# A two-layer recurrent network with mixtures of experts: layer 0 as one group of blocks, layer 1's blocks in two packed stretches

## The chip, the cores and the metric

The kernel runs on one core of one Trainium2 chip. The metric is the device time of one execution in microseconds (us), lower is better. In what follows the engines have the profile's names: PE (TensorE, matmuls), PEld (its weight loads), DVE (VectorE), ACT (ScalarE), POOL (GpSimd) and SP (SyncE, which here only issues transfers).

## What is computed

The input is 8 sequences of 512 tokens of 128 values. Two layers follow one another, and each has the form x + s * silu(f), where s is a recurrent mixer of the normalised x and f a mixture of experts:

```python
xn = layernorm(x)
# layer 0: s from a decayed running sum of the tokens before
prev_t = sum over u < t of d**(t-1-u) * xn_u
v_in, r_in = mixes of xn and prev
s = sigmoid(r_in @ Wr.T) * (v_in @ Wv.T @ Wo.T)
# f: a shared MLP for every token, and 2 of 8 expert MLPs (128 -> 512 -> 128, relu)
x = x + s * silu(shared + routed)
xn = layernorm(x)
# layer 1: a selective scan, 16 states for each of the 128 channels
h = exp(dt_t * A) * h + (dt_t * x_t) * B_t      # 16 h per channel
y_t = sum over the 16 states of h * C_t
s = y @ Wout.T + bout
# f: 2 of 8 expert MLPs (gelu), then a layernorm
x = x + s * silu(layernorm(routed))
```

## The kernel before

**Blocks.** A token's two experts are found by routing. Its normalised row is written by an indirect transfer (POOL, `scatter`) into the region of each of its experts in `rows_in`. The rows of an expert are then worked through in blocks of 256 rows. A block needs its rows and the 578 KB of its expert's weights (`fetch`, on SP), two transposes (`turn` on PE, copied out by `take_rows` on ACT), eight products to the 512 hidden values (`up` in two halves, PE, into PH), the activation (`hidden`, ACT), eight products back in two halves (`down`, PE, into the only bank PY), the addition of the bias (`take`, DVE, into one of two buffers `yb`), and the store into `rows_out` (`keep`, on SP). Later each token's two results are collected by indirect transfers (POOL, `gather`), eight for a sequence. Since the counts are known only at run time, a group gets as many blocks as it can need at most: the rows of 4 sequences (two "pairs") are a group, 23 blocks, and there are two groups for each layer, 92 blocks. The shared MLP of layer 0 is 16 more units of the same form with fixed weights. Blocks and shared units together are the 108 `UNITS` of `units()` (L14), numbered in the order in which they run.

**States.** Layer 1's scan is run as 128 "states" t = 16 b + n, one for each sequence b and state n. For a state, ACT makes `abar`, the exponentials over the 512 tokens (`decays`, L805), PE spreads B and C over the partitions (`spread_b`, L607, and `spread_c`, L615, two products each), DVE multiplies (`state_in`, L1209), scans along the tokens (`state_scan`, L1215) and multiplies by C (`state_out`, L1223), and POOL adds the result to y (`sum_state`, L958). There are four buffers for the scan's result, two banks PB and one PC.

**Order.** `plan()` (L29 to 204) makes one list of stages, `PLAN`, and each engine walks it and issues its own part, in that order; semaphores join them. So what stands behind what on each engine is fixed by the list. `half()` (L44) puts one half of the next unit's up, the take of the unit before, one half of the down of the unit before, the turn one unit ahead and the fetch two ahead. The list begins with a prelude: routing of pairs 0 and 1, their 32 scatters, layer 0's first group with the routing and scatters of pairs 2 and 3 and the mixers (`mix`, `r_in`, `v_in`) between its blocks, the gathers of sequence 0, and sequence 0's way to layer 1's input (`weigh_a`, `weigh_b`, `tanh`, `x1`, `power1`, `nmr1`, `xn1`, `x1T`, `dt`, `soft`, `set`). Then comes the loop over the 128 states. In each stand the `abar` to be made ahead (one at a time up to state 44, then batches of 4 and 8, since exponential and gelu need different tables of ACT), the spread of B for the next state, the scan, as many halves of units as are due (`due`, L179 to 185: layer 0's second group by state 46, layer 1's first group over states 47 to 82, its second over 83 to 118), the spread of C, and what `extra` holds for this state: `put` (L123) places there the chains of the other sequences into layer 1, layer 1's routing and scatters, `project`, and the gathers and last stages (`chain2`) of the first sequences. A tail after the loop finishes the last four sequences with a gather of each in turn.

Queues: SP issues `fetch`, `keep` (L423), `x_load`, `x_store`, `load`, the zero rows (`open`) and the results. The kernel's small products all use one bank GM, handed from stage to stage in the list's order.

## Time and profile before

| | us |
|---|---|
| median of 3 runs | 1017.37 (1009.21 to 1020.21) |
| the profiled execution, its own time | 1013.43 |
| its span, first to last instruction | 1011.6 |
| PE busy in the span | 743.1 (73%) |
| PEld busy | 623.7 (62%) |
| DVE busy | 611.6 (60%) |
| ACT busy | 477.5 (47%) |
| POOL busy | 438.2 (43%) |

The mean granted clock of TensorE in that execution was 0.857 of full speed. Busy shares are averages over stages that are very different: the prelude ends and scan 0 starts at 314 us, the last scan ends near 940, and what follows is the tail. The rows of a timeline give the start, the duration, the engine, the source line, the operation, its output and input with their shapes, how many instructions the row holds, and in brackets how long the engine was idle before and what ended that.

### The profile page before, as it was taken

The page shows a single profiled execution, that of the slowest core. Times are in us where ns is not written, and L with a number is a line of the kernel's source. Part 1 is how long each engine was busy: PE and PEld are TensorE (multiplying, and loading weights), DVE is VectorE, ACT ScalarE, POOL GpSimd, SP SyncE. Part 2 cuts the span into 40 slices and gives each one's busy share as a digit, 9 for nine tenths or more (in the row PEclk, how much of TensorE's full clock was granted, in tenths as well). Part 3 has the DMA queues.
Part 4 walks back from the last instruction along what each step waited for, and adds up shares of the span by engine and source line. Part 5 has one row for each costly group of instructions (what it writes and reads, how often), then busy time and mean ns, then how long its engine had stood idle before and what let it go on. Part 6 is the DMA issues. An engine that isn't in the chain of part 4 may idle for free.

```text
span 1011.6 us, 13929 instructions
## 1 busy us (share of the span) xinstructions
PE 743.1 (73%) x3956; PEld 623.7 (62%) x3956; DVE 611.6 (60%) x1411; ACT 477.5 (47%) x989; POOL 438.2 (43%) x405
## 2 busy tenths in 40 slices
PE   3956897967657979987898688796788868597200
PEld 2845886956645857876687566675677657575100
DVE  5245413222437997888676868795558657777343
ACT  1241543423355475554666375654456465651022
POOL 2461143333035457473237372566346445223771
PEclk9867997987679899999999799998989778897555
DMA  8133274652032143343445343444335344321121
GB/s 266 39 113 109 69 224 133 216 165 58 0 116 80 53 143 129 117 143 101 131 141 162 120 122 117 133 140 132 116 113 164 108 132 134 112 84 37 39 66 41
DMA packets 81474, 116.83 MB, mean 115 GB/s; under 512 B 10868, under 2 KB 65397, under 8 KB 81398
## 3 DMA queue, kind: packets, MB, share of 16 engines
q1 hardware_dynamic: 72194, 98.89, 31.5%
q0 software_dynamic: 8192, 16.79, 5.2%
q8 instruction: 32, 0.52, 0.2%
q10 hardware_dynamic: 1012, 0.25, 0.1%
q14 instruction: 44, 0.36, 0.1%
...
## 4 chain that ended last, share of the span: by engine, by line
PE 39%; DVE 22%; issue 13%; ACT 11%; POOL 10%; SPq 2%; DMA 2%; DVEq 0%; POOLq 0%; ACTq 0%
PE PY L582 12%; PE PH L572 10%; POOL xin L954 3%; ACT abar L813 3%; POOL rows_in L932 3%; PE GX L498 2%; PE GM L554 2%; DVE hb L1220 2%; DVE hb L1230 2%; POOL y L965 2%; DVE PB L1213 2%; POOL abar L954 2%; PE PC L604 2%; PE PB L604 1%; PE PC L605 1%
## 5 line engine op out<-in xcount | busy, mean ns | idle before, releaser
L582 PEld LDWEIGHTS PY<-wst,hid 128*128 128x128 f32 x1472 | 209.9, 209 | 83.4 <-ACT hid L732 41.6
L582 PE MATMUL PY<-wst,hid 128*128 128x128 f32 x1472 | 214.9, 293 | 62.8 <-DVE yb L1157 36.5
L965 POOL TENSOR_TENSOR y<-y,hb 128x512 f32<-128x512 f32 x120 | 153.5, 1279 | 226.6 <-DVE hb L1230 225.2
L732 ACT ACTIVATE hid<-PH,wst 128x256 f32<-128x256 f32 x368 | 153.2, 470 | 147.2 <-PE PH L572 145.4
L572 PE MATMUL PH<-xgT,wst 128*128 128x256 f32 x736 | 207.3, 407 | 7.7 <-ACT xgT L718 6.8
L932 POOL DMA_INDIRECT rows_in<-xr,slot x128 | 127.9, 999 | 133.3 <-issue 65.4
L572 PEld LDWEIGHTS PH<-xgT,wst 128*128 128x128 f32 x736 | 146.0, 207 | 33.5 <-issue 8.4
L1220 DVE TENSOR_TENSOR_SCAN hb<-abar,PB 128x512 f32<-128x512 f32 x128 | 155.3, 1213 | 1.1
L1157 DVE TENSOR_TENSOR yb<-PY,wst 128x256 f32<-128x256 f32 x92 | 38.8, 422 | 147.4 <-PE PY L582 146.9
L954 POOL DMA_INDIRECT xin<-rows_out,yslot x96 | 94.9, 989 | 48.9 <-issue 45.8
L1230 DVE TENSOR_TENSOR hb<-hb,PC 128x512 f32<-128x512 f32 x120 | 79.6, 664 | 29.6 <-PE PC L605 29.6
L604 PE MATMUL PC<-bch,pick 128*128 128x512 f32 x128 | 65.9, 514 | 30.5 <-DVE hb L1230 28.6
L604 PE MATMUL PB<-bch,pick 128*128 128x512 f32 x128 | 72.3, 565 | 0.0
L732 ACT ACTIVATE hid<-PH,sw 128x256 f32<-128x256 f32 x64 | 26.8, 469 | 61.3 <-PE PH L572 61.3
L498 PE MATMUL GX<-ident,xg 128*128 128x128 f32 x184 | 39.0, 297 | 20.9 <-DMA xg<-rows_in 20.9
L605 PE MATMUL PB<-bcl,pick 128*128 128x512 f32 x128 | 54.3, 424 | 0.0
L605 PE MATMUL PC<-bcl,pick 128*128 128x512 f32 x128 | 53.5, 418 | 0.0
L582 PEld LDWEIGHTS PY<-sw,hid 128*128 128x128 f32 x256 | 40.4, 229 | 19.1 <-issue 13.6
L582 PE MATMUL PY<-sw,hid 128*128 128x128 f32 x256 | 41.3, 314 | 14.5 <-DVE sy L1157 14.5
L954 POOL DMA_INDIRECT abar<-rows_out,yslot x32 | 32.8, 1025 | 42.2 <-DMA rows_out<-yb 23.2
L604 PEld LDWEIGHTS PC<-bch,pick 128*128 128x128 f32 x128 | 26.3, 205 | 38.5 <-DVE hb L1230 35.6
L1213 DVE TENSOR_TENSOR PB<-tr,PB 128x512 f32<-128x512 f32 x64 | 44.1, 690 | 9.2 <-PE PB L605 8.7
...
## 6 DMA issues: line engine op xcount, KB each, us to landing
...
rows_in<-xr,slot POOLq DMA_INDIRECT x128
...
```

What stands on the lines that cost most here:

```text
L498: last = pe.transpose(bank[:, j * P:(j + 1) * P], src[:, j0 + j, :], ident[:, :])
L572: last = pe.matmul(PH[h][:, i * BLOCK:(i + 1) * BLOCK], w_first(w, 2 * h + i), x, start=True, stop=True)
L582: last = pe.matmul(PY[:, j * P:(j + 1) * P], hid[m % 2][c][:, j * P:(j + 1) * P], w_second(w, c), start=c == 0, stop=c == C - 1)
L604: pe.matmul(bank[:, :], pick[:, n % HALF, :], bch[:, s, :], start=True, stop=False)
L605: pe.matmul(bank[:, :], pick[:, n % HALF, :], bcl[:, s, :], start=False, stop=True).then_inc(done, 1)
L732: last = act.activation(hid[m % 2][c][:, :], PH[h][:, i * BLOCK:(i + 1) * BLOCK], ACT.Relu if layer0(m) or m not in ORD else ACT.Gelu, bia ...
L932: pool.indirect_dma_start(xg_row[:, :], bass.IndirectOffsetOnAxis(ap=slot[layer][:, p, at:at + 1], axis=0), rows_of[:, c, :], None).then_i ...
L954: pool.indirect_dma_start(yt[i][:, k, c, :], None, yg_row[o][:, :], bass.IndirectOffsetOnAxis(ap=yslot[layer][:, p, at:at + 1], axis=0)).t ...
L965: pool.tensor_tensor(y[b % 2][:, :], y[b % 2][:, :], hb[t % HST][:, :], ALU.add).then_inc(y_sum, 1)
L1213: dve.tensor_tensor(PB[t % 2][:, :], u[b % 2][:, :], PB[t % 2][:, :], ALU.mult).then_inc(bx_made, 1)
L1220: dve.tensor_tensor_scan(hb[t % HST][:, :], abar[:, t % AST, :], PB[t % 2][:, :], 0.0, ALU.mult, ALU.add).then_inc(scan_made, 1)
L1230: dve.tensor_tensor(out[:, :], hb[t % HST][:, :], PC[:, :], ALU.mult).then_inc(m_made, 1)
```

## The change

Layer 0 becomes one group: all four pairs are scattered in the prelude (64 indirect transfers), with the mixers of sequences 0 to 5 and eight shared units ordered between the scatters, and its 39 blocks then run in a row. Layer 1 keeps two groups of 23 blocks, so that there are 85 blocks and 101 units. Six of the eight shared units that are left run before state 0, two in states 0 to 3.

In the state loop the number of halves for each state stands in the string `PACE`; a 2 is a whole unit. With the times of `AT` and `clash()`, which moves a stage later where GM would be taken twice, the scatters of layer 1's pair 0 stand at states 11 to 14, of pair 1 at 23 to 26, of pair 2 at 52 to 55 and of pair 3 at 62 to 65. The packed stretches are states 29 to 48 (20 blocks) and 66 to 91 (26 blocks, the first three of the earlier group); no blocks stand between and after. `half()` now puts both halves of an up together, and both of the down of the unit before; the take comes a unit later. `begin` sets how far fetches and turns may run ahead. B is spread two states ahead. The exponentials are made eight at a time from state 4 on (at 36, 44, 68, 76 and 84 within the packed stretches). The first stages of the gathers of sequences 4 to 7 stand at states 22, 28, 34 and 40. The last four sequences' gathers stand at states 113 to 129, 16 scans before the end, and only what is left after state 127 stands behind the loop.

`keep` (one unit late), `x_load`, `x_store` and `load` go from SP's queue to ACT's. There are four `yb` instead of two, eight `x1T` instead of four, a semaphore of its own for odd and for even pairs' scatters, and 3 transfers that zero spare rows instead of 28. `mix` is split in two stages.

```diff
+PAIRS = [[0, 1, 2, 3], [], [0, 1], [2, 3]]
...
+BLOCKS = [(len(p) * 2 * S * K - E) // BLOCK + E if p else 0 for p in PAIRS]
...
-    for g in range(GROUPS):
-        out += [("shared", b, h) for b in range(g * GB, (g + 1) * GB) for h in range(2)]
-        out += [("block", g, k) for k in range(NB)]
-    for g in range(GROUPS):
-        out += [("block", GROUPS + g, k) for k in range(NB)]
+    for o in range(4):
+        if o < 2:
+            out += [("shared", *divmod(i, 2)) for i in (range(LEAD) if o == 0 else range(LEAD, 2 * B))]
+        out += [("block", o, k) for k in range(BLOCKS[o])]
...
+AT = {
+    "gather0": [22, 28, 34, 40],
+    "chain": [2, 5, 28, 34, 40, 46],
+    "route1": [4, 9, 40, 52],
+    "dt": [11, 24, 40, 56, 72, 88, 104],
+    "gather1": [76, 80, 86, 92, 113, 117, 121, 126],
+    "chain2": [82, 86, 92, 98, 117, 122, 126, 130],
+    "single": 4,
+}
+PACE = "1" * 8 + "0" * 16 + "2" * 25 + "0" * 17 + "2" * 27 + "0" * 40
...
+    def down(upto):
+        while downs[0] < upto:
+            out.append(("down", *divmod(downs[0], 2)))
+            downs[0] += 1
+
+    def ahead(m):
+        for at_most, done, stage in ((m + 2, fetched_to, "fetch"), (m + 1, turned_to, "turn")):
+            while done[0] <= min(at_most, limit[0] - 1):
+                if done[0] in ORD:
+                    out.append((stage, done[0]))
+                done[0] += 1
+
     def half():
 
         m, h = divmod(at[0], 2)
-        if m < len(UNITS):
-            out.append(("up", m, h))
+        if m == limit[0]:
+            take(m - 1)
+            down(2 * m)
+            return False
         if h == 0:
+            ahead(m - 1)
+            out.extend((("up", m, 0), ("up", m, 1)))
             take(m - 1)
-        if 0 <= m - 1 < len(UNITS):
-            out.append(("down", m - 1, h))
-        if h == 0 and m + 1 in ORD:
-            out.append(("turn", m + 1))
-        if h == 0 and m + 2 in ORD:
-            out.append(("fetch", m + 2))
+            ahead(m)
+        else:
+            down(2 * m)
         at[0] += 1
+        return True
...
+    def begin(o):
+        limit[0] = ENDS[o] + (2 * B - LEAD if o == 0 else 0)
+        ahead(at[0] // 2)
...
+    halves(1)
+    for stages in (
+            [*mix(0), *scatters(0, 1)[0:3]], [("r_in", 0), ("stats", 3), ("power", 3)], [("v_in", 0), *scatters(0, 1)[3:]],
+            [*mix(1)], [("xT", 2), ("rows", 2), ("nT", 4)], [("nT", 5), ("r_in", 1)], [("logits", 2)], [("route", 2), ("v_in", 1)],
+            [("rank", 0, 2), ("place", 0, 2), *scatters(0, 2), ("xT", 3)], [("norm", 2), *mix(2)], [("r_in", 2)],
+            [("v_in", 2), ("rows", 3), ("nT", 6)], [("nT", 7), *mix(3)], [("logits", 3), ("route", 3)]):
+        go(*stages)
+        halves(1)
+    upto(2 * LEAD)
+    go(("rank", 0, 3), ("place", 0, 3), *scatters(0, 3), ("open", 0, 0), ("r_in", 3), ("v_in", 3), ("xT", 4), *mix(4), ("xT", 5),
+       ("r_in", 4), ("norm", 3), ("v_in", 4), *mix(5), ("xT", 6), ("r_in", 5))
+    begin(0)
+    for stages in ([("v_in", 5), ("xT", 7), *mix(6)], [("r_in", 6)], [("v_in", 6)], [*mix(7)], [("r_in", 7)], [("v_in", 7)],
+                   [("weight", 0), ("yslot", 0, 0)], [("weight", 1)], [("weight", 2)], [("weight", 3)]):
+        go(*stages)
+        halves(2)
+    upto(2 * ENDS[0])
     halves(2)
-    go(("open", 0, 0), *mixer(0)[0:6])
+    take(ENDS[0])
+
+    go(*gathers(0, 0), *gathers(0, 1), ("x_load", 0), ("x_load", 1))
+    halves(6)
...
+    def clash():
+        held = None
+        for t in sorted(extra):
+            for s in extra[t]:
+                if s == held:
+                    held = None
+                elif s[0] in GM_STAGES:
+                    if held:
+                        return True
+                    held = (GM_HELD[s[0]], *s[1:]) if s[0] in GM_HELD else None
+        return False
...
+    t = 0
+    for p in range(NP):
+        t = put(max(AT["route1"][p], turned[2 * p + 1], t - 3), [[("logits1", p)], [("route1", p)], [("gate", p)]])
+        t = put(t, [[("weight1", p), ("rank", 1, p)], [("place", 1, p)]])
+        t = put(t, [scatters(1, p)[2 * i:2 * i + 2] for i in range(4)])
+        for g in range(2):
+            if p == PAIRS[2 + g][-1]:
+                put(t - 4, [[("open", 1, g)]])
+                put(t, [[("yslot", 1, g)], [("begin", 2 + g)]])
...
+    made = 4
     for t in range(B * NS):
         b, n = divmod(t, NS)
-        if t + 4 < single:
-            go(("abar", t + 4, t + 5))
-        elif t == single - 4:
-            go(("abar", single, single + 4))
-        elif t == single:
-            go(("abar", single + 4, single + 8))
-        elif t >= single and n == 4:
-            go(("abar", b * NS + 8, b * NS + 16))
-        elif t >= single and n == 15 and b + 1 < B:
-            go(("abar", (b + 1) * NS, (b + 1) * NS + 8))
-        if t + 1 < B * NS:
-            go(("spread_b", t + 1))
-        take(at[0] // 2 - 1)
+        known = NS * sum(s[0] == "dtu" for s in out)
+        if t < AT["single"]:
+            end = min(t + 5, known)
+        elif t + 5 > made or t % 8 == 4:
+            end = min(made // 8 * 8 + 8, known, t + 12)
+        else:
+            end = made
+        if end > made:
+            go(("abar", made, end))
+            made = end
+        take(downs[0] // 2)
         go(("scan", t))
         if t > 0:
             go(("m", t - 1), ("sum", t - 1))
-        if t < 47:
-            due = base + (one - base) * (t + 1) // 47
-        elif t < 83:
-            due = one + 2 * NB * (t - 46) // 36
-        else:
-            due = one + 2 * NB + 2 * NB * (t - 82) // 36
-        upto(min(due, 2 * len(UNITS) + 2))
+        halves(int(PACE[t]))
+        if at[0] == 2 * limit[0]:
+            half()
         go(("spread_c", t))
+        if t + 2 < B * NS:
+            go(("spread_b", t + 2))
         if t + 1 < B * NS:
             go(("bx", t + 1))
-        go(*extra.get(t, ()))
+        for s in extra.get(t, ()):
+            if s[0] == "begin":
+                begin(s[1])
+            else:
+                go(s)
...
-        def keep(m):
-            _, o, k = UNITS[m]
-            q = ORD[m]
-            sp.wait_ge(y_made, m + 1)
-            sp.dma_start(yg_d[o][k], yb[q % 2][:, :, :].rearrange("p j d -> p (j d)")).then_inc(y_out[q % 2], 16)
-
-        def x_load(b):
-            if b >= 2:
-                sp.wait_ge(x1_out[b % 2], 16 * (b // 2))
-                sp.wait_ge(xn1_made, b - 1)
-            sp.dma_start(xres[b % 2][:, :, :], x_tok[b]).then_inc(xres_in[b % 2], 16)
-
-        def x_store(b):
-            sp.wait_ge(x1_made, b + 1)
-            sp.dma_start(x1_tok[b], xres[b % 2][:, :, :]).then_inc(x1_out[b % 2], 16)
...
+        def keep(m):
+            o, q = UNITS[m][1], ORD[m]
+            act.wait_ge(y_made, m + 1)
+            act.dma_start(yg_d[o][UNITS[m][2]], yb[q % YST][:, :, :].rearrange("p j d -> p (j d)")).then_inc(y_out[q % YST], 16)
```

## Rows read from the trace of the kernel before

**Rows 1.** Windows: start:end, length, busy PE, PEld, DVE, ACT, POOL, clock, DMA, GB/s

```profile
118.00:222.00 104.00, 88.76 (x577) 81.17 (x575) 28.60 (x148) 43.18 (x101) 34.07 (x33) 0.92 0.58 179
314.00:413.00 99.00, 85.08 (x461) 70.77 (x460) 88.16 (x208) 58.55 (x121) 51.84 (x47) 0.93 0.35 107
314.00:941.00 627.00, 509.01 (x2656) 419.21 (x2654) 474.04 (x903) 344.41 (x685) 301.06 (x270) 0.90 0.38 119
712.00:920.00 208.00, 164.00 (x831) 135.84 (x829) 139.57 (x230) 116.71 (x231) 82.84 (x74) 0.88 0.38 118
920.00:941.00 21.00, 13.77 (x42) 8.22 (x40) 19.91 (x26) 0.00 (x0) 13.53 (x12) 0.76 0.14 41
```

**Rows 2.** Table of waits, DVE: line, released by: us in total, times, longest

```profile
DVE yb L1157 <- PE PY L582: 146.9, 53, 9.9
```

**Rows 3.** Timeline of DVE, prelude, blocks alone: start, duration, instruction, idle before

```profile
140.96 0.42 DVE L1157 TENSOR_TENSOR yb<-PY,wst 128x256 f32<-128x256 f32 x1 [3.31 <-PE PY L582]
144.69 0.43 DVE L1157 TENSOR_TENSOR yb<-PY,wst 128x256 f32<-128x256 f32 x1 [3.31 <-PE PY L582]
```

**Rows 4.** Timeline of DVE, states with no block: scan to scan

```profile
928.61 1.22 DVE L1220 TENSOR_TENSOR_SCAN hb<-abar,PB 128x512 f32<-128x512 f32 x1
931.05 1.22 DVE L1220 TENSOR_TENSOR_SCAN hb<-abar,PB 128x512 f32<-128x512 f32 x1
```

**Rows 5.** Waits of SP's queue, and one store issued by it

```profile
SPq L427 <- DVE yb L1157: 401.8, 84, 13.9
718.21 0.43 SPq L427 DMA_DIRECT2D rows_out<-yb  x1
```

**Rows 6.** Timeline of POOL, prelude: first and last of 32 scatters, one power

```profile
32.91 1.19 POOL L932 DMA_INDIRECT rows_in<-xr,slot  x1 [18.34 <-DVE slot L1094]
80.59 0.97 POOL L932 DMA_INDIRECT rows_in<-xr,slot  x1 [0.30 <-issue]
106.07 2.93 POOL L908 TENSOR_TENSOR rstdp<-varp,half 128x16 f32<-128x16 f32 x1 [24.51 <-DVE varp L1013]
```

**Rows 7.** Timeline, last scatter of layer 1, first up products after it

```profile
713.76 0.96 POOL L932 DMA_INDIRECT rows_in<-xr,slot  x1 [0.30 <-issue]
719.90 1.91 PE L572 MATMUL PH<-xgT,wst 128*128 128x256 f32 x4
```

**Rows 8.** Timeline of PE, a mixer's product in the prelude

```profile
91.49 1.13 PE L554 MATMUL GM<-wa,vin 128*128 128x128 f32 x8 [0.78 <-ACT tr L740]
```

**Rows 9.** Timeline, last take of group 0 (DVE), first gather (POOL)

```profile
234.96 0.42 DVE L1157 TENSOR_TENSOR yb<-PY,wst 128x256 f32<-128x256 f32 x1 [3.09 <-PE PY L582]
237.95 0.98 POOL L954 DMA_INDIRECT abar<-rows_out,yslot  x1 [23.20 <-DMA rows_out<-yb]
```

**Rows 10.** Timeline of DVE: normalisation of sequence 0, scan 0, scan 22

```profile
290.71 0.16 DVE L1193 SCALAR_TENSOR_TENSOR nmr<-mv,rstd 128x4 f32<-128x4 f32 x1 [0.83 <-POOL rstd L914]
314.31 1.21 DVE L1220 TENSOR_TENSOR_SCAN hb<-abar,PB 128x512 f32<-128x512 f32 x1
413.05 1.21 DVE L1220 TENSOR_TENSOR_SCAN hb<-abar,PB 128x512 f32<-128x512 f32 x1
```

**Rows 11.** Page's costliest groups: the sum of a state on POOL

```profile
L965 POOL TENSOR_TENSOR y<-y,hb 128x512 f32<-128x512 f32 x120 | 153.5, 1279 | 226.6 <-DVE hb L1230 225.2
```

**Rows 12.** Timeline of PE: spreads of a state, and up products of a block

```profile
921.08 0.39 PE L604 MATMUL PB<-bch,pick 128*128 128x512 f32 x1
921.31 0.40 PE L605 MATMUL PB<-bcl,pick 128*128 128x512 f32 x1
137.03 1.03 PE L572 MATMUL PH<-xgT,wst 128*128 128x256 f32 x4
```

**Rows 13.** Timeline of ACT: a batch of eight abar, the table load behind

```profile
812.46 5.01 ACT L813 ACTIVATE abar<-dif,aneg 128x512 f32<-128x512 f32 x8
817.48 1.28 ACT L732 ACT_TABLE_LOAD   x1
```

**Rows 14.** Timeline of POOL: last gather of the tail

```profile
990.43 0.95 POOL L954 DMA_INDIRECT abar<-rows_out,yslot  x1 [3.13 <-issue]
```

366 lines of the change are left out of this document (183 added, 183 removed).

## The prediction

> **What bounds the kernel now.** I read first the busy time of each engine by stretch. From scan 0 at 314 to 941 us PE is busy 509 of 627 us (81%) and DVE 474 (76%) [rows 1]: neither is full, because stretches with different limits are averaged. In 314 to 413 (states 0 to 21) DVE is busy 88 of 99 us and PE 85; in 712 to 920, where the last group's 23 blocks are spread over 36 states, PE 164 of 208 (79%), DVE 140, and nothing is full: a wait sets the pace. The table of waits names it: DVE waited 146.9 us at the take (L1157) for the down product [rows 2], though the adding is 0.42 us. A block in the state loop pays a round trip up, ACT, down, take. In the prelude the same round trip is pipelined: takes lie 3.73 us apart while nothing else is there [rows 3]. And a state with no block costs 2.43 us from scan to scan [rows 4], although the granted TensorE clock was 0.76 around them [rows 1]. So blocks and states each have a known price alone; the question is what a state with a whole block costs. SP stood 401.8 us at L427, the store of a block's rows [rows 5], and everything behind it in SP's order stood with it.
>
> **The change part by part**, as times in the span of the profiled execution.
>
> (a) *64 scatters before the first block.* POOL issued 32 from 32.91 to 80.59, so 47.7/31 = 1.54 each; plain spacing is nearer 1.3, every eighth costs more. I take 1.50. Two power operations of 2.93 [rows 6] now stand between them. 32.9 + 64 x 1.50 + 5.9 = 134.8. From the last scatter's issue to the first up product it took 719.90 - 713.76 = 6.1 us before [rows 7]: first up near 140. Routing of pairs 2 and 3 must keep pace with POOL; if it is late the term grows, at 1.3 a scatter it is 13 us smaller. The mixers 0 to 5 and eight shared units lie under these 107 us and are costed at nothing, since POOL's row of scatters covers them; without that cover a mixer product costs 1.13 [rows 8].
>
> (b) *39 blocks in a row instead of 23 + 23 with their padding.* 39 x 3.73 = 145.5, and six mixer products x 1.13 = 7: last take near 292. The bounds are 3.73 [rows 3] and the 104 us stretch from 118 to 222, where PE was busy only 88.8 [rows 1].
>
> (c) *To scan 0.* Last take to first gather was 237.95 - 234.96 = 3.0 [rows 9]; one shared unit of 3.7 comes between, so 299. Sixteen gathers x 1.5 = 24 now stand in POOL's order ahead of the power that the normalisation needs (before, eight): 323. From that normalisation to scan 0 it was 314.31 - 290.71 = 23.6 [rows 10], the same chain: **scan 0 at 347**, 33 later than before. That is the price; what follows must pay it back.
>
> (d) *States 0 to 21* have no blocks now save four shared halves' worth. DVE had 88.16 us of work there [rows 1], 3.4 of it the eight takes that go. 84.8 at the share DVE reached when it was the bound, 19.91/21 = 0.948 [rows 1], is 89.4 (before 413.05 - 314.31 = 98.7, [rows 10]): state 22 at 436.
>
> (e) *POOL ahead of the first packed state.* At states 22 to 26 the plan puts 8 gathers and 16 scatters on POOL, and the first block's fetch on SP waits for the last. 24 x 1.5 + 4 sums x 1.28 [rows 11] + 6.1 [rows 7] = 47: up at 483. The states between are hidden in it, since PE's order puts the spread behind the up.
>
> (f) *20 packed states (29 to 48).* PE bound: a block 3.73 + four spreads of 0.235 [rows 12] = 0.94 + the other products. The last comes from 314 to 941: 509 less 72 units x 3.73 less 128 x 0.94 leaves 120, or 0.94 a state; that busy time was at a mean clock of 0.90, scaled to full it is 458, leaving 0.54. So a packed state is 5.21 to 5.61, I take 5.41: 108. The waits of [rows 2] go, because up, down and take of one unit now lie in three states. The abar batch on ACT is 5.01 with two table loads of 1.28 [rows 13], 7.6 in one piece, against 5.41 with about 2 of it spoken for: 0 to 4.1 late, I take 2 each, two batches. State 49 at 595.
>
> (g) *States 49 to 61, none packed.* 13 x 3.66 to 4.07; 3.66 is (474 - 30 of takes)/128/0.948 [rows 1], 4.07 is 89.4/22. I take 3.85, 50. Sixteen scatters in four states cost POOL 29 where DVE needs 15; four buffers hide part, I take 8 of 0 to 15: 653.
>
> (h) *Second bubble*, states 62 to 68: 16 x 1.5 + 8 x 1.28 + 6.1 = 40: 693. (i) *23 packed states* x 5.41 = 124, and 2 more batches: 128, so 821. (j) *21 states without blocks* (92 to 112) x 3.66 = 77: 898. (k) *The tail* is POOL's: 32 gathers x 1.5 + 16 sums x 1.28 + 3 = 72, last gather near 970. Before, 1011.6 - 990.43 = 21.2 [rows 14] passed from the last gather to the end: 991. With the 1.85 that lie around the span, **993 us** against 1013.4 for the profiled execution (which is 0.4% under the median of the runs, 1017.4).
>
> **Moving keep, x_load, x_store and load from SP to ACT's queue** I cost at nothing: SP's waits at L427 leave with them, an issue there was 0.43 us [rows 5], and 85 of them are 37 us spread over ACT, busy 344 of 627 us [rows 1]. Behind a keep on ACT now stand the hidden activations; it comes one unit late, so the take it waits for is done. If not, each late keep holds up PE too; that is in rival D. The shorter queue lets fetches start sooner (a gain I do not count). Fewer units (101 for 108) are already in the sums.
>
> **The rivals.**
>
> *B, more gain.* Packed states at 5.21 (-9) and half of both bubbles hidden, since gathers and scatters overlap DVE's states (-22): about 962. For it: the waits of [rows 2] are the largest on DVE. Against: POOL's order is fixed by the plan.
>
> *C, no change.* Mixers, stores on ACT and weight transfers share the stretch of the 39 blocks, and PE reaches there the share that it had from 118 to 222, 88.8/104 = 85% [rows 1]: a block 4.37 instead of 3.73, 39 x 0.64 = 25: 1018. For it: that stretch was of the same kind. Against: the takes at 3.73 [rows 3] had no mixer beside them, and most of mine will have none.
>
> *D, slower.* A packed state waits as states did from 712 to 920: PE at 164/208 = 79% makes 5.61 into 7.1 us. 43 x 1.7 = 73: 1066. It decides from a pace of 5.41 + 20.4/43 = 5.88 on. For it: all engines' orders are in one list, DVE carries 2.43 + 0.42 us of a packed state, and POOL one sum and up to two transfers, 1.3 to 4.3. Against: with takes and spreads a state ahead, no result is needed in the state that makes it.
>
> *E, the clock.* After the 5 us stall at 719 the four up matmuls took 1.91 us, 1.03 at full clock [rows 7, 12]. So work after a stall is dearer: at half clock a block's 3.73 is 7.5, 3.8 more. If each of seven stalls (five batches, two bubbles) leaves one cold block, 27: 1020. The page "TensorE: Matmul & The Clock Gate" of the Trainium skill, section "HAM oscillation — how this bites in real kernels", says that a kernel whose bursts are parted by waits keeps falling back to the lower clock; by that rule the change, which parts packed from empty stretches, would end at that time. This trace agrees that the clock falls after a stall (0.76 from 920 to 941, [rows 1]); against it, the states at the low clock kept 2.43 us [rows 4], so outside packed stretches the clock costs nothing.
>
> **How the numbers follow.** My sum (970 to 1005 within its own bounds of bubbles, batches and pace) gets 0.45, B 0.15, C 0.17, D 0.18, E 0.05. A measurement of this kernel can tell about 1% from no change. Faster by more: all but a little of A, and B, 0.58; within 1%: most of C and E, 0.19; slower: D and the ends of C and E, 0.23. The range 950 to 1035 leaves out the worst of D and the best of B, under 2 in 10.
>
> **What would show it.** Right: first up at 140, scan 0 near 347, takes 3.73 apart over 39 blocks, scans of packed states 5.2 to 5.6 apart with PE over 90% busy, two PE gaps of 40 us or so before states 29 and 69, DVE's wait at L1157 nearly gone, POOL the last engine in the tail. Wrong: scan to scan near 7 with waits at hid or PY (D), takes about 4.4 apart in the prelude (C), gaps under 20 us (B), the granted clock under 0.8 in a packed stretch (E), or a scan 0 past 360 because slots came late.

## The result and the profile after

The change makes the kernel slower: 1044.04 us in the median of 4 runs (1038.68 to 1047.65) against 1016.5 (1009.21 to 1020.21) for the kernel before, a ratio of 1.0276 (1.0203 to 1.0349). The forecast was 993 us and faster.

| | before | after |
|---|---|---|
| median of the runs, us | 1016.5 | 1044.04 |
| span of the profiled execution | 1011.6 | 1041.7 |
| scan 0 | 314.3 | 346.6 |
| scan 0 to scan 127 | 624.1 | 658.5 |
| scan 127 to the end | 73.2 | 36.5 |
| PE busy | 743.1 | 739.4 |
| mean granted clock | 0.857 | 0.799 |

The rows of the scans say where it went. The prelude costs 32.3 more, as foreseen, and the tail gives 36.7 back. But the loop over the states, out of which about 23 units went (by the up products of PE behind scan 0: 70 units before, 47 after), takes 34.5 longer instead of becoming shorter. That is the thing to be explained.

The changed kernel by stretch (start:end, length, busy us of PE, PEld, DVE, ACT and POOL with counts, granted clock, DMA share, GB/s), cut near the scans where a stage of the prediction begins or ends. A bubble is a stretch in which PE waits for POOL's transfers before the blocks can begin. The rows are the 39 blocks, states 0 to 21, the first bubble up to the first packed up product, the first packed stretch, states 49 to 61, the second packed stretch, states 92 to 111, and states 112 to 126:

```profile
140.00:300.00 160.00, 156.71 (x1071) 145.00 (x1072) 34.91 (x86) 84.34 (x204) 0.00 (x0) 0.97 0.67 207
346.64:450.30 103.66, 67.54 (x246) 47.15 (x246) 84.71 (x199) 41.44 (x78) 46.48 (x41) 0.74 0.08 26
450.30:503.04 52.74, 17.74 (x40) 10.46 (x41) 35.03 (x63) 12.05 (x21) 37.94 (x37) 0.58 0.27 86
503.04:622.50 119.46, 106.89 (x630) 91.62 (x630) 80.12 (x169) 74.72 (x164) 45.07 (x41) 0.94 0.54 166
622.50:685.60 63.10, 43.31 (x130) 30.14 (x129) 48.76 (x105) 21.33 (x35) 32.16 (x29) 0.64 0.06 23
...
727.85:871.28 143.43, 126.64 (x733) 107.97 (x731) 84.86 (x143) 85.08 (x181) 53.80 (x48) 0.94 0.47 144
871.28:946.00 74.72, 42.02 (x97) 22.86 (x98) 68.89 (x111) 30.32 (x55) 33.32 (x29) 0.66 0.12 32
946.00:1005.17 59.17, 29.39 (x75) 16.35 (x74) 51.15 (x80) 14.45 (x29) 41.33 (x39) 0.64 0.14 35
```

The reader sees two kinds of rows. The stretch of the 39 blocks is full (PE 156.7 of 160, clock 0.97), as in [rows 3] and unlike the 118 to 222 of [rows 1]. The two packed stretches are nearly full on PE, but not quite: 12.6 and 16.8 us of them are idle at a clock of 0.94. And the states without blocks, which alone had cost 2.43 us [rows 4], cost 4.7 (states 0 to 21, the first four of which still hold two shared units), 4.9 (49 to 61), 3.7 (92 to 111) and 3.9 (112 to 126).

The takes of the blocks in the prelude, the normalisation of sequence 0 and scan 0, on DVE:

```profile
288.80 0.42 DVE L1221 TENSOR_TENSOR yb<-PY,wst 128x256 f32<-128x256 f32 x1 [3.31 <-PE PY L611]
292.54 0.42 DVE L1221 TENSOR_TENSOR yb<-PY,wst 128x256 f32<-128x256 f32 x1 [3.31 <-PE PY L611]
299.56 0.42 DVE L1221 TENSOR_TENSOR yb<-PY,wst 128x256 f32<-128x256 f32 x1 [3.09 <-PE PY L611]
...
327.98 0.16 DVE L1257 SCALAR_TENSOR_TENSOR nmr<-mv,rstd 128x4 f32<-128x4 f32 x1 [4.37 <-POOL rstd L973]
...
346.64 1.21 DVE L1284 TENSOR_TENSOR_SCAN hb<-abar,PB 128x512 f32<-128x512 f32 x1
```

Blocks alone still come 3.7 us apart (the last two rows are two blocks apart), and scan 0 stands at 346.64 where the forecast had 347. From the table of waits of the whole execution (line, released by: us, times, longest), with the last line from the kernel before:

```profile
DVE yb L1221 <- PE PY L611: 206.0, 65, 10.3
PE PC L633 <- DVE hb L1294: 137.3, 56, 9.6
PE PH L601 <- ACT xgT L769: 22.3, 6, 6.7
PE PH L572 <- ACT xgT L718: 6.8, 4, 2.3
```

The wait of [rows 2] did not shrink, it grew from 146.9 to 206.0. 107.3 of it lies ahead of scan 0, where DVE has little else to do and is not the bound; in packed states it shows where PE came late, not why. The third line says more: PE itself stood 22.3 us, in six places, for the copy of a turn on ACT, where the kernel before had 6.8 in four. Four of the six (18.2 us) stand behind a batch of exponentials, the other two (2.1 and 2.0) behind a table switch for another function (L842).

One such place, in state 76. ACT:

```profile
769.81 1.28 ACT L863 ACT_TABLE_LOAD   x1
...
771.74 4.39 ACT L863 ACTIVATE abar<-vin,aneg 128x512 f32<-128x512 f32 x7
776.14 1.28 ACT L783 ACT_TABLE_LOAD   x1
777.44 0.47 ACT L783 ACTIVATE hid<-PH,wst 128x256 f32<-128x256 f32 x1
777.81 1.19 ACT L783 ACTIVATE hid<-PH,wst 128x256 f32<-128x256 f32 x3
778.88 0.40 ACT L769 ACTIVATE xgT<-GX 128x256 f32<-128x256 f32 x1
```

PE in the same time:

```profile
773.42 0.39 PE L634 MATMUL PB<-bcl,pick 128*128 128x512 f32 x1
779.38 3.73 PE L601 MATMUL PH<-xgT,wst 128*128 128x256 f32 x8 [5.56 <-ACT xgT L769]
...
783.16 1.95 PE L611 MATMUL PY<-wst,hid 128*128 128x128 f32 x16
```

And DVE's scans, first scans 70 and 71, in the same stretch with no batch near, then scans 77 and 78:

```profile
737.87 1.21 DVE L1284 TENSOR_TENSOR_SCAN hb<-abar,PB 128x512 f32<-128x512 f32 x1
...
742.53 1.21 DVE L1284 TENSOR_TENSOR_SCAN hb<-abar,PB 128x512 f32<-128x512 f32 x1
```

```profile
773.27 1.21 DVE L1284 TENSOR_TENSOR_SCAN hb<-abar,PB 128x512 f32<-128x512 f32 x1
...
785.50 1.21 DVE L1284 TENSOR_TENSOR_SCAN hb<-abar,PB 128x512 f32<-128x512 f32 x1
```

A packed state takes 4.66 us where nothing is in its way (that is a block's 3.73 and four spreads' 0.94). Here ACT loads the exponential's table at 769.81, makes eight `abar`, loads the other table and only then makes the hidden values of the unit whose up product is long done, and behind them the copy `xgT` that the next up product needs (778.88). PE had run out of work at 773.8, waited 5.56, and its next up products came at the lower clock: 3.73 instead of 1.89 us, with a granted clock of 0.52 over them. The sixteen down products behind them were fast again (1.95 us, clock 1.00). From scan to scan that is 12.23 instead of 4.66: **here the batch of 7.6 us cost 7.6 us.** Over the two packed stretches PE waited 25.8 us for ACT, these 22.3 for the copy and 3.5 for hidden values behind the batch at state 68, and the first up products behind the five batches took 17.1 us together where five at the full clock take 9.5.

### The profile page after: what moved, and what is told of

It is laid out like the page before. It is cut to its first block, busy times and chain, and to the rows that moved or that the text cites. A ratio compares the mean times of both kernels' runs of the same rounds, so it can differ in the third digit from the quotient of the medians.

```text
span 1041.7 us, 13299 instructions
## 1 busy us (share of the span) xinstructions
PE 739.4 (71%) x3772; PEld 596.0 (57%) x3772; DVE 614.4 (59%) x1383; ACT 447.3 (43%) x947; POOL 436.6 (42%) x405
## 4 chain that ended last, share of the span: by engine, by line
PE 37%; POOL 20%; issue 18%; DVE 14%; ACT 8%; DMA 2%; ACTq 1%; SPq 1%; DVEq 0%; POOLq 0%
PE PY L611 13%; PE PH L601 13%; POOL rows_in L991 10%; POOL y L1024 4%; ACT abar L863 3%; POOL abar L1013 3%; DVE hb L1284 2%; DVE hb L1294 2%; POOL xin L1013 2%; PE GX L526 2%; DVE PB L1277 1%; PE PC L633 1%; PE GM L630 1%; DVE st L1057 1%; PE PB L633 1%
## 5 line engine op out<-in xcount | busy, mean ns | idle before, releaser
L783 ACT ACTIVATE hid<-PH,wst 128x256 f32<-128x256 f32 x340 | 140.8, 471 | 122.7 <-PE PH L601 121.0
L601 PE MATMUL PH<-xgT,wst 128*128 128x256 f32 x680 | 172.7, 400 | 26.1 <-ACT xgT L769 22.3
L633 PE MATMUL PC<-bch,pick 128*128 128x512 f32 x128 | 81.5, 637 | 138.3 <-DVE hb L1294 137.3
L611 PE MATMUL PY<-wst,hid 128*128 128x128 f32 x1360 | 167.8, 277 | 2.4 <-DVE yb L1221 2.4
L611 PEld LDWEIGHTS PY<-wst,hid 128*128 128x128 f32 x1360 | 160.7, 194 | 3.9 <-issue 2.3
L991 POOL DMA_INDIRECT rows_in<-xr,slot x128 | 127.9, 1000 | 82.9 <-issue 64.6
L601 PEld LDWEIGHTS PH<-xgT,wst 128*128 128x128 f32 x680 | 132.1, 201 | 52.8 <-issue 35.5
L1284 DVE TENSOR_TENSOR_SCAN hb<-abar,PB 128x512 f32<-128x512 f32 x128 | 155.3, 1213 | 11.3 <-POOL y L1024 10.3
L1221 DVE TENSOR_TENSOR yb<-PY,wst 128x256 f32<-128x256 f32 x85 | 35.9, 423 | 206.1 <-PE PY L611 206.0
L1013 POOL DMA_INDIRECT xin<-rows_out,yslot x96 | 92.9, 968 | 57.2 <-issue 54.9
L1013 POOL DMA_INDIRECT abar<-rows_out,yslot x32 | 32.3, 1009 | 184.6 <-DMA rows_out<-yb 167.6
L633 PE MATMUL PB<-bch,pick 128*128 128x512 f32 x128 | 63.0, 492 | 2.1 <-DVE hb L1284 2.1
L634 PE MATMUL PC<-bcl,pick 128*128 128x512 f32 x128 | 62.9, 491 | 0.0
L853 ACT ACTIVATE bch<-GM 128x512 fp32r<-128x512 f32 x32 | 19.0, 593 | 97.1 <-PE GM L630 97.0
L526 PEld LDWEIGHTS GX<-ident,xg 128*128 128x128 f32 x170 | 24.4, 147 | 44.3 <-DMA xg<-rows_in 35.7
L611 PE MATMUL PY<-sw,hid 128*128 128x128 f32 x256 | 37.1, 306 | 16.9 <-DVE sy L1221 16.9
```

What stands on the lines that cost most here:

```text
L526: last = pe.transpose(bank[:, j * P:(j + 1) * P], src[:, j0 + j, :], ident[:, :])
L601: last = pe.matmul(PH[h][:, i * BLOCK:(i + 1) * BLOCK], w_first(w, 2 * h + i), x, start=True, stop=True)
L611: last = pe.matmul(PY[:, j * P:(j + 1) * P], hid[m % 2][c][:, j * P:(j + 1) * P], w_second(w, c), start=c == 0, stop=c == C - 1)
L633: pe.matmul(bank[:, :], pick[:, n % HALF, :], bch[:, s, :], start=True, stop=False)
L634: pe.matmul(bank[:, :], pick[:, n % HALF, :], bcl[:, s, :], start=False, stop=True).then_inc(done, 1)
L783: last = act.activation(hid[m % 2][c][:, :], PH[h][:, i * BLOCK:(i + 1) * BLOCK], ACT.Relu if layer0(m) or m not in ORD else ACT.Gelu, bia ...
```

## The experiments

Each is the changed kernel with the edit shown. The prelude is the same in nearly all of them, and yet scan 0 fell between 343.7 and 349.6 in their profiled executions; so a few us of a total are not to be read. Stages are steadier: states 112 to 126 and the tail took 59.2 to 59.7 and 36.5 or 36.6 in all kernels that leave blocks and spreads there alone and the batches in their place. But scan 0 to 22 comes in two forms that no edit explains: in e1, e2, e5, e7, e9 and e11 DVE waits 2.7 us for a shared unit's product and 0.5 for a product of the routing, in the changed kernel, e4, e6, e8, e10 and e12 0.2 and nothing. Two kernels are to be compared there only within one form. The stages, from scan to scan, in the profiled executions:

| us | to scan 0 | 0-22 | 22-29 | 29-49 | 49-62 | 62-69 | 69-92 | 92-112 | 112-127 | to the end |
|---|---|---|---|---|---|---|---|---|---|---|
| before | 314.3 | 98.7 | 28.2 | 79.5 | 72.7 | 44.4 | 129.0 | 112.2 | 59.3 | 73.2 |
| after | 346.6 | 103.7 | 36.8 | 135.4 | 63.1 | 42.2 | 143.4 | 74.7 | 59.2 | 36.5 |
| e1_spread | 345.8 | 105.4 | 37.1 | 113.3 | 71.3 | 46.2 | 101.3 | 83.2 | 66.1 | 36.5 |
| e2_batch_late | 348.9 | 105.4 | 37.1 | 130.7 | 62.8 | 44.0 | 138.3 | 76.5 | 60.5 | 36.5 |
| e3_warm | 346.7 | 106.6 | 36.9 | 135.8 | 64.1 | 43.6 | 140.1 | 88.1 | 62.5 | 35.2 |
| e4_keep_sp | 345.1 | 102.6 | 37.1 | 133.7 | 61.7 | 42.8 | 143.5 | 74.8 | 59.2 | 36.5 |
| e5_gather_early | 343.7 | 105.4 | 35.1 | 132.5 | 62.6 | 42.5 | 143.4 | 74.8 | 59.3 | 36.5 |
| e6_no_batch | 346.7 | 103.7 | 37.1 | 123.1 | 60.8 | 42.5 | 123.2 | 74.8 | 59.5 | 36.6 |
| e7_single | 349.6 | 102.1 | 37.1 | 136.6 | 63.2 | 42.5 | 143.5 | 74.8 | 59.4 | 36.5 |
| e8_all | 346.3 | 93.4 | 40.3 | 108.0 | 66.6 | 45.2 | 102.0 | 84.5 | 65.9 | 36.5 |
| e9_scatter_single | 349.3 | 97.4 | 37.0 | 138.9 | 61.7 | 43.0 | 144.3 | 75.5 | 59.7 | 36.5 |
| e10_spread_no_batch | 345.8 | 102.9 | 37.1 | 111.9 | 66.1 | 45.4 | 95.5 | 84.4 | 65.7 | 36.5 |
| e11_all_early | 348.9 | 97.3 | 38.5 | 116.7 | 65.4 | 33.3 | 108.5 | 80.6 | 65.8 | 36.5 |
| e12_best | 345.2 | 93.4 | 37.1 | 117.4 | 62.3 | 33.6 | 106.4 | 83.2 | 65.9 | 36.5 |

**The packing undone: e1_spread.**

```diff
-PACE = "1" * 8 + "0" * 16 + "2" * 25 + "0" * 17 + "2" * 27 + "0" * 40
+PACE = "1" * 8 + "0" * 21 + "1" * 30 + "2" * 8 + "0" * 2 + "1" * 42 + "2" * 2 + "0" * 20
```

> One edit: PACE is stretched, so that group 2's 23 blocks lie over states 29 to 66 (half a block a state in 30 of them) and group 3's over 69 to 112; all else as in the changed kernel. Theory 'empty states are not cheap' (states 49 to 61 and 92 to 111 cost 4.9 and 3.7 us with no block in them, since DVE and the small chains set their pace): a state with half a block costs about 4.4, so that states 29 to 112 take 84 x 4.4 = 370 us instead of 443 from the first packed up product to scan 112, total 40 to 75 us shorter. Rival 'packing itself is sound, only the batches of exponentials and the two bubbles cost': the spread states wait as those of the kernel before did from 712 to 920 (5.8 us a state with 0.64 of a block, so about 5.2 here), 84 x 5.2 = 437, total within 10 us of the changed kernel.

1008.19 us, ratio to the kernel before 0.994 (0.9887 to 0.9993). Scan 29 to 112 fell from 458.9 to 415.3, 5.0 us a state. So without the packing the change is about even with the kernel before: it is the packed form that made it slower, through what e6 and e10 take apart. The two stretches of the new form by busy time (as above):

```profile
488.20:672.78 184.58, 143.85 (x709) 117.80 (x710) 132.19 (x279) 99.03 (x196) 89.38 (x81) 0.83 0.38 117
718.95:903.50 184.55, 152.81 (x775) 123.60 (x774) 158.56 (x249) 123.73 (x239) 88.61 (x78) 0.93 0.39 118
```

DVE is busy 72% and 86% here and PE 78% and 83%. Neither is full, but the blocks now lie in states that would have cost 3.7 to 4.9 us without them. 36 us shorter is just under the theory's 40 to 75 and far from the rival's 10; but the 5.0 us a state are nearer the rival's 5.2 than the theory's 4.4, so a state with half a block was not as cheap as the theory had it.

**What a batch costs: e6_no_batch.**

```diff
             for t in range(first, end):
...
+                if first >= 40 and t < end - 1:
+                    continue
-                act.activation(abar[...], dt[...], ACT.Exp, scale=aneg[...]).then_inc(abar_made, 1)
+                i = act.activation(abar[...], dt[...], ACT.Identity if first >= 40 else ACT.Exp,
+                                   scale=0.0 if first >= 40 else aneg[...])
+                i.then_inc(abar_made, end - first if first >= 40 else 1)
```

> Leaves out most of the exponentials from state 40 on: ACT makes one of each batch, with an operation that needs no other table, so the scans there run on other values; every other instruction and wait stays. It measures what the batches cost in and after the packed stretches. Theory 'each batch exposes nearly all of its 7.6 us, since the blocks' buffers let PE run only one unit ahead': the five batches within packed states (and three in empty states) cost 5 x 6 to 7.5, total 28 to 40 us shorter, and packed states without a chain all near 4.7. Rival 'other waits take their place' (dt and set chains, DVE): less than 15 shorter.

1008.94 us, ratio 0.9995 (0.9949 to 1.004). Of the 33.8 us of span, 12.3 fall between scans 29 and 49 (two batches) and 20.2 between 69 and 92 (three), 6.2 and 6.7 each; all other stages moved by 2.3 or less. The two packed stretches, from first up product or scan to scan:

```profile
503.00:610.58 107.58, 104.72 (x631) 90.83 (x632) 79.62 (x168) 60.67 (x146) 45.57 (x41) 0.97 0.60 187
713.90:837.12 123.22, 119.28 (x733) 103.11 (x731) 84.28 (x142) 66.62 (x155) 53.95 (x48) 1.00 0.54 167
```

PE is 97% busy at a clock of 0.97 and 1.00, so without batches a packed stretch is bound by PE, and the pace is the 5.4 of the forecast: 107.6/20 = 5.38 and 123.2/23 = 5.36. PE's wait for the copy of a turn, 22.3 us in the changed kernel, is nearly gone; what is left are the two waits that are not behind a batch:

```profile
PE PH L601 <- ACT xgT L769: 4.2, 2, 2.2
```

So 21.6 of PE's 25.8 us of waiting for ACT were the batches', and with the 7.6 by which the first products behind them were dearer that is 29.2 of the 32.5 us by which the two stages became shorter.

**The batch behind the blocks: e2_batch_late.**

```diff
-        if end > made:
-            go(("abar", made, end))
-            made = end
         take(downs[0] // 2)
         go(("scan", t))
...
         if at[0] == 2 * limit[0]:
             half()
+        if end > made:
+            go(("abar", made, end))
+            made = end
         go(("spread_c", t))
```

> One edit: the batch of exponentials stands behind the state's blocks in the list instead of ahead of them, so that ACT makes the hidden values and the copy of the next turn first. Theory 'the batch holds up the copy of the turn' (PE idle 5.6 and 6.7 us before the up product, then up products at half clock, 3.4 to 3.7 instead of 1.9, so 7.5 for each of five batches): one state's slack of 4.7 us is won for each, PE waits about 2.5 instead, total 15 to 25 us shorter, and the gap from scan 77 to 78 falls from 12.2 to 7 or 8. Rival 'the batch is ACT work that has to be waited for wherever it stands': the wait moves one state on, total within 5 us.

1037.92 us, ratio 1.0197 (1.0152 to 1.0243). The two packed stages became 4.7 and 5.1 us shorter, 2 for each batch in the mean (0.8 to 4.9, read from scan to scan). The rival was nearer: the long gap moved one state on, from scans 77 and 78 (12.2) to 78 and 79 (11.0). PE can be only one unit ahead of ACT (two banks PH and two sets of `hid`), ACT has some 2.4 us of a packed state free (4.66 less four activations of 0.47 and a copy of 0.4), and 7.6 do not fit into that.

**Both: e10_spread_no_batch** is e1's PACE with e6's edit.

> The stretched PACE of e1_spread, and most of the exponentials from state 40 on left out as in e6_no_batch (the scans there run on other values). In the packed form leaving them out was worth 33.8 us of span. Theory 'with half a block a state ACT and PE have room, so that the batches are mostly hidden, and that is what stretching won': scan 49 to 112 is at most 10 us shorter than the 302 of e1_spread, total 996 to 1008. Rival 'the batches cost the same there, and stretching won by using DVE's time in the empty states': 25 to 35 shorter than e1_spread, total 973 to 983.

993.33 us, ratio 0.9833 (0.978 to 0.9886); span 991.3, 14.8 less than e1_spread. It lies between the two theories, nearer the first (scan 49 to 112 was 10.6 shorter, 291.4 against 302.0): in the stretched form the batches still cost 15 of the 34 us. So the 36 us that stretching won are of two kinds. The batches became cheaper by 34 - 15 = 19, and stretching alone, without batches in either form (e6 against e10), won 15.6 in the medians. That these 15.6 come from blocks lying in states that DVE and the chains make long anyway is how I read the busy times of e1; no run tried it by itself.

**The low clock: e3_warm.**

```diff
-        def spread(n, s, bank, done):
+        def spread(n, s, bank, done, t):
+            for _ in range(2 if PACE[t] == "0" else 0):
+                pe.matmul(bank[:, :], pick[...], bch[:, s, :], start=True, stop=False)
+                pe.matmul(bank[:, :], pick[...], bcl[:, s, :], start=False, stop=True)
```

> One edit: in states whose PACE is 0, PE makes each spread three times over instead of once (the same values), so that it is busier there; it leaves nothing out. Theory 'the low clock makes the empty states long' (granted clock 0.58 to 0.75 there, logits 3.4 us and a spread 0.63): the granted clock rises to 0.85 or more, states 8 to 28 and 49 to 61 become 10% shorter, first packed up products take 1.9, total 10 to 25 us shorter. Rival 'DVE and order set the empty states': no shorter in spite of the higher clock, or longer by up to 82 x 0.9 = 74 us where the spread is in the chain.

1065.96 us, ratio 1.0494 (1.0457 to 1.053). Its states 0 to 21, 49 to 61 and 92 to 111:

```profile
346.69:453.30 106.61, 88.78 (x360) 68.37 (x360) 84.08 (x198) 41.45 (x78) 47.47 (x42) 0.82 0.08 26
625.93:690.05 64.12, 54.15 (x232) 41.04 (x231) 48.13 (x104) 21.36 (x35) 32.04 (x29) 0.92 0.07 23
873.80:961.87 88.07, 67.44 (x248) 48.97 (x249) 69.72 (x112) 31.27 (x56) 33.92 (x29) 0.90 0.10 27
```

The clock rose from 0.74, 0.64 and 0.66 to 0.82, 0.92 and 0.90, and the stages took 106.6, 64.1 and 88.1 instead of 103.7, 63.1 and 74.7. Keeping the clock up in this way does not pay, and where the spread is in the chain (92 to 111) the added products cost 13.4 us. Whether the low clock by itself makes these states longer stays open, since the run changes two things. In states 0 to 21 DVE now stood 8.7 us for the tripled spreads, which the changed kernel does not have:

```profile
DVE PB L1280 <- PE PB L637: 6.3, 9, 1.4
DVE hb L1297 <- PE PC L637: 2.4, 3, 1.3
```

In states 49 to 61 it stood 9.2 us for the spreads (2.1 in the changed kernel), while its waits for the routing's products and ACT's copies fell from 10.7 to 5.9. A gain from the clock can lie in the second and be eaten up by the first.

**The stores' queue: e4_keep_sp** issues `keep` on SP again.

```diff
-            act.wait_ge(y_made, m + 1)
-            act.dma_start(yg_d[o][UNITS[m][2]], yb[q % YST]...).then_inc(y_out[q % YST], 16)
+            sp.wait_ge(y_made, m + 1)
+            sp.dma_start(yg_d[o][UNITS[m][2]], yb[q % YST]...).then_inc(y_out[q % YST], 16)
```

> One edit: the stores of blocks' rows (keep) go back from ACT's queue to SP's, at the same places in the list; x_load, x_store and load stay on ACT. My prediction's theory 'costs nothing on either': within 5 us of the changed kernel. Rival 'a store on ACT's queue holds up the hidden values': total 10 to 30 us shorter, and the copy of the turn on ACT comes earlier in every packed state. Third possibility, fetches stand behind the stores on SP: longer by about 1 us a block, 40 us.

1041.36 us, ratio 1.0267 (1.0214 to 1.032), every stage within 2 us. The store costs nothing that the runs can tell on either queue.

**States 0 to 21 and the first bubble: e5, e7, e9.** DVE's idle stretches of the changed kernel between scans 0 and 22, each with what ended it (idle us and releaser in brackets):

```profile
409.14 0.69 DVE L1271 TENSOR_TENSOR bcl<-GM,bch 128x512 fp32r<-128x512 f32 x1 [4.27 <-ACT bch L853]
...
422.25 1.22 DVE L1284 TENSOR_TENSOR_SCAN hb<-abar,PB 128x512 f32<-128x512 f32 x1 [0.88 <-POOL y L1024]
...
430.01 1.22 DVE L1284 TENSOR_TENSOR_SCAN hb<-abar,PB 128x512 f32<-128x512 f32 x1 [3.99 <-POOL y L1024]
...
437.19 0.23 DVE L1133 TENSOR_TENSOR key<-GM,cols 128x64 f32<-128x64 f32 x1 [1.87 <-PE GM L558]
...
450.14 0.17 DVE L1140 TENSOR_SCALAR wgt<-th 128x8 f32<-128x8 f32 x1 [4.64 <-ACT th L869]
```

These five are 15.7 of DVE's 18.9 idle us: behind ACT, behind POOL's sums, behind PE. And the first bubble, POOL from scan 22 on, then PE:

```profile
453.59 0.98 POOL L1013 DMA_INDIRECT xin<-rows_out,yslot  x1
...
466.58 1.01 POOL L991 DMA_INDIRECT rows_in<-xr,slot  x1 [0.30 <-issue]
...
492.51 0.97 POOL L991 DMA_INDIRECT rows_in<-xr,slot  x1 [0.30 <-issue]
```

```profile
498.50 0.69 PE L526 MATMUL GX<-ident,xg 128*128 128x128 f32 x2 [11.66 <-DMA xg<-rows_in]
...
503.04 3.60 PE L601 MATMUL PH<-xgT,wst 128*128 128x256 f32 x8
```

The gathers (L1013) and the scatters (L991) follow one another on POOL. Six us after the last issue the first block's turn runs (before, 6.1 passed to the up product itself, [rows 7]), but then the up product waits 4.5 more: `begin` lets two turns go ahead of it, and the rows of the second land at 502.5.

```diff
 e5_gather_early
-    "gather0": [22, 28, 34, 40],
+    "gather0": [18, 28, 34, 40],
 e7_single
-    "single": 4,
+    "single": 28,
 e9_scatter_single
-        t = put(t, [scatters(1, p)[2 * i:2 * i + 2] for i in range(4)])
+        t = put(t, [[s] for s in scatters(1, 0)] if p == 0 else [scatters(1, p)[2 * i:2 * i + 2] for i in range(4)])
```

> One edit: the eight gathers of sequence 4 stand at states 18 and 19 instead of 22 and 23, in a stretch where POOL was idle for 17 of 22 us (431 to 453). Theory 'POOL's row of transfers sets the first bubble' (gathers and scatters stood back to back on POOL from 453.6 to 493.5): eight transfers of 1.5 leave it, the first packed up product comes 8 to 12 us earlier after scan 22, total 8 to 12 shorter. Rival 'the states before the bubble pay for it, or routing sets it': the scatters start no earlier, or states 18 to 21 get longer by the same; total within 4 us.

1036.52 us, ratio 1.0284 (1.0225 to 1.0343): no gain that the runs can tell. In the trace the first packed up product came 47.4 us after scan 22 (449.1 to the 496.53 below) instead of 52.7; the other kernels with the packed form had 52.1 to 54.9. The states before did not pay for it: scan 0 to 22 took 105.4, as in e1 and e2, which have the same form of that stage without this edit. The theory's size was too large by half.

```profile
496.53 3.62 PE L601 MATMUL PH<-xgT,wst 128*128 128x256 f32 x8
```

> One edit: the exponentials are made one a state up to state 27 as in the kernel before up to state 44, instead of eight at a time from state 4 on; batches stay in the packed stretches. From scan 0 to scan 22 the changed kernel took 103.7 us with DVE busy 84.7; DVE stood 4.3 us for bcl behind ACT, and 4.6 for the gate's weights, both right behind a batch on ACT. Theory 'the batches cost the empty states too': scan 0 to 22 takes 92 to 96, total 8 to 15 us shorter. Rival 'DVE and POOL set these states, ACT's waits only move': scan 0 to 22 stays at 100 or more, total within 4 us.

1044.09 us, ratio 1.0345 (1.0282 to 1.0408). Scan 0 to 22 took 102.1: the theory of the batches in the empty states missed its 92 to 96. The wait for the gate's weights fell from 4.6 to 0.4. The wait of 2.7 for the shared unit's product stood in this execution; against e1, e2 and e5, where it stood too, the stage was 3.3 shorter.

> One edit: the scatters of layer 1's pair 0 stand one stage (two transfers) a state at states 11 to 18, as in the kernel before, instead of two stages a state at 11 to 14. From scan 0 to scan 22 all edits together took 93.4 us, the changed kernel 103.7, and neither the single exponentials (102.1) nor the early gathers (105.4) did it. Theory 'four transfers a state keep POOL's sum, and with it the scan, back (5 + 1.3 us a state against 3.8)': scan 0 to 22 takes 93 to 97, total 7 to 11 shorter. Rival 'only the combination does': 101 or more, total within 3 us.

1039.8 us, ratio 1.0286 (1.0227 to 1.0344). Scan 0 to 22 took 97.4, 6.3 less than in the changed kernel and 8.0 less than in e1, e2 and e5, which have the wait of 2.7 as this execution has. The two waits for POOL's sums were gone from it. In the total this can't be told from no change: in that execution scan 0 came 2.6 later and scans 29 to 49 took 3.5 longer.

**Versions to beat both: e8_all, e11_all_early, e12_best.** e8_all is e1's PACE with the edits of e2, e5 (at state 19), e7 and e9; e11_all_early is without e7's and has group 2's whole blocks ahead of its halves; e12_best is e11 with e7's.

```diff
 e11_all_early, e12_best
-PACE = "1" * 8 + "0" * 16 + "2" * 25 + "0" * 17 + "2" * 27 + "0" * 40
+PACE = "1" * 8 + "0" * 21 + "2" * 8 + "1" * 30 + "0" * 2 + "1" * 42 + "2" * 2 + "0" * 20
```

> All edits that took a wait away, together: PACE stretched (36 us shorter alone), batch behind the blocks (6 shorter alone), sequence 4's gathers earlier, exponentials one a state up to 27, and pair 0's scatters one stage a state instead of two (POOL's scatters held the scan for 4.9 us). Theory 'these are separate waits': the sum, 36 + 6 + 10 + 12 + 4 = 68 less than the changed kernel, about 975, faster than the kernel before by 4%. Rival 'they hide behind one another': 995 to 1008, no better than the stretched PACE alone.

992.69 us, ratio 0.9853 (0.9775 to 0.9931). Of the 68, 51 came: 17.7 us off the theory's 975, 2.3 below the rival's range. Two terms of the sum, the 10 of e5 and the 12 of e7, had not come in full alone either; still, 15.5 us were won beyond e1_spread.

> A version to beat both: stretched PACE with group 2's eight whole blocks first (states 29 to 36) and half blocks behind them up to 66, the batch behind the blocks, sequence 4's gathers at 19, pair 0's scatters one stage a state; the exponentials from state 4 on stay in eights. Theory 'whole blocks cost more beside routing (states 59 to 66 took 8.6 each with it)': scan 49 to 69 shrinks from 112 to 100 or less, scan 29 to 49 grows by less, total 980 to 988. Rival 'the first stretch is set by the chains of sequences 4 to 7, whatever the blocks': scan 29 to 69 stays at 220, total 990 to 996.

986.4 us, ratio 0.9756 (0.9702 to 0.981). Against e8_all, scan 49 to 69 fell from 111.8 to 98.7 and scan 29 to 49 grew by 8.7, as the theory had it.

> e11_all_early with the exponentials one a state up to 27. Scan 0 to 22 was 97.3 with the single scatters alone and 93.4 where the single exponentials were added (e8_all); alone these had given 1.6. Theory 'the two waits lie behind one another in the same states, so the second pays once the first is gone': scan 0 to 22 takes 93 to 94 again, total 3 to 5 us under e11_all_early, 981 to 984. Rival 'that was the difference of two executions': 97, total 986 to 990.

984.01 us, ratio 0.9735 (0.9649 to 0.9821), the fastest; faster than the kernel before by 2.7%, with an interval of 1.8 to 3.5%. Scan 0 to 22 took 93.4 in both kernels that have e7's and e9's edits, 97.4 and 97.3 in those with e9's alone and 102.1 with e7's alone. The number of the first theory came, but not its reason: first e9, then e12.

```profile
366.03 0.42 DVE L1221 TENSOR_TENSOR sy<-PY,sw 128x256 f32<-128x256 f32 x1 [2.68 <-PE PY L611]
...
359.44 0.42 DVE L1221 TENSOR_TENSOR sy<-PY,sw 128x256 f32<-128x256 f32 x1 [0.17 <-PE PY L611]
```

Of the 4 us, 2.5 are this wait and 0.5 the routing's, which e7 shows too in spite of its edit and the changed kernel does not; that is the rival, a difference of two executions. Only the wait for the gate's weights, 1.3 in e9 and none in e12, is left to the single exponentials. The total was 2.4 us under e11's, less than the spread of either. The stretches 0 to 22, 29 to 62 and 69 to 112 of e12_best:

```profile
345.20:438.64 93.44, 62.64 (x226) 42.49 (x227) 85.27 (x198) 38.99 (x74) 50.41 (x46) 0.73 0.10 31
475.73:655.41 179.68, 149.75 (x772) 123.81 (x771) 132.82 (x282) 104.63 (x213) 86.59 (x79) 0.86 0.43 132
688.98:878.57 189.59, 153.14 (x779) 123.78 (x780) 159.66 (x249) 124.26 (x240) 90.53 (x79) 0.92 0.41 126
```

## Why the prediction was wrong

Its own steps, in us, the predicted span 991 against 1041.7. (a) is read on PE, turns and first up product of the 39 blocks:

```profile
140.43 0.69 PE L526 MATMUL GX<-ident,xg 128*128 128x128 f32 x2 [9.95 <-DMA xg<-rows_in]
143.43 0.69 PE L526 MATMUL GX<-ident,xg 128*128 128x128 f32 x2 [2.31 <-DMA xg<-rows_in]
143.91 1.91 PE L583 MATMUL GM<-wa,vin 128*128 128x128 f32 x8
...
147.33 2.35 PE L601 MATMUL PH<-xgT,wst 128*128 128x256 f32 x8
```

and the other steps from the stages and rows above:

| step | predicted | measured | off |
|---|---|---|---|
| (a) first up product | 140 | 147.3 | +7 |
| (b) from it to the last take | 152 | 152.2 | 0 |
| (c) scan 0 | 347 | 346.6 | 0 |
| (d) scan 0 to 22 | 89.4 | 103.7 | +14.3 |
| (e) scan 22 to the first packed up product | 47 | 52.7 | +5.7 |
| (f) from it to scan 49 | 112 | 119.5 | +7.5 |
| (g) scan 49 to 62 | 58 | 63.1 | +5.1 |
| (h) scan 62 to 69 | 40 | 42.2 | +2.2 |
| (i) scan 69 to 92 | 128 | 143.4 | +15.4 |
| (j) scan 92 to 113 | 77 | 77.2 | 0 |
| (k) scan 113 to the end | 93 | 93.2 | 0 |

- **(a) to (c), right in the sum, in part by luck.** The price of one group in the prelude was foreseen to a microsecond, but two errors cancelled. In (a), the second turn (143.43), a mixer's product and four transposes of the input stood ahead of the first up product (147.33), 6.9 us behind the first turn. In (c), no shared unit comes between the last take (299.56) and the first gather (302.68 on POOL), and from the normalisation to scan 0 it was 18.7 instead of 23.6.
- **(f) and (i), the term of the batches was mis-sized.** This is the step that failed. Four batches at 2 us made 8; leaving them out was worth 32.5 in the two stages, and five fall there, 6.5 each. The pace without them was right (5.38 and 5.36 against 5.41). I set a batch's 7.6 us against a whole state of ACT with 2 spoken for, as if ACT could make up for it before PE noticed. But the copy of the turn stands behind the hidden values and these behind the batch, in the state in which PE needs it; PE has one unit of run-ahead, and e2 shows that even a state more gains only 2 a batch in the mean. What the bound of 0 to 4.1 left out was the second thing behind the batch on ACT's queue, and the lower clock of the first products after the wait (7.6 us over the five).
- **(d), the share of DVE.** The work was right, 84.7 us against 84.8. The share was taken from states with nothing but scans (0.948, [rows 1]); with routing, scatters and step sizes in them it was 0.82. Shown: 8.0 us are the scatters put two stages a state (e9 against e1, e2 and e5), and with the single exponentials it is 10.3 of 14.3 (e8 and e12 against the changed kernel, all without the wait of 2.7). The rest fits the one wait for ACT's copy of a set (4.3) that stayed in e12, which no run took away.
- **(e), (g).** The bubble was POOL's, as said, and about 5 us of it could be had (e5); what I had not put in were the 4.5 us for the second turn. In states 49 to 61 the eight us for POOL's scatters were put on the wrong engine: DVE waited 0.6 us for POOL's sums there, but 3.9 and 3.5 for the products of the routing on PE and 3.3 for ACT. That is read from the trace of the changed kernel, no run tried it.
- **Moving the stores, right:** nothing (e4).
- **(j), (k), right**, 0.2 off each.
- **The rivals.** The time lies between A and D, and D's point was passed: a packed state took 119.5/20 = 5.97 and 143.4/23 = 6.24, where D turned the sign at 5.88 (5.93 over both, if the 8 us that the sum had for batches beside its pace are taken off). But D's mechanism, waits in every packed state, is not what happened: five states behind a batch took 10.0 to 13.0 us, and the same five 4.6 to 6.8 without the batches (e6). B did not happen, both bubbles stood in full. C did not either, the 39 blocks ran at 3.7. E's price was at most half of what I gave it: the first up products after a stall were dearer by 1.8 us at state 76 and by 0.9 to 1.8 behind the five batches, not 3.8, since the down products behind them were fast again.

The rule that was weighed with E, in "TensorE: Matmul & The Clock Gate" of the Trainium skill, section "HAM oscillation — how this bites in real kernels", is borne out as far as it goes: after PE's wait of 5.56 us the granted clock was the lower one (3.73 instead of 1.89 us for eight products). It was not what made the change slower: behind the five batches the lower clock is 7.6 of 32.5 us, and PE's waiting for ACT is 21.6. What it costs in the states without blocks stays open (e3_warm).

What the forecast of the whole missed beyond the terms: it took for a state without a block the share of DVE from states that had nothing else to do, 3.66 to 4.07 us, and so counted emptying states as a gain. In the changed kernel states 0 to 28, 49 to 61 and 92 to 126 cost 337.5 us for 77, 4.4 each. If 4.4 is taken for all 83 states from scan 29 to 112 (an estimate from those rows), the 46 blocks add 415.3 - 83 x 4.4 = 50 us in e1, 1.1 a block, and 94 in the changed kernel, 2.0 a block. So a block laid in halves into such states cost about half of what it cost packed, batches and bubbles included.
